# A rewritten two-layer expert kernel: sorted tokens in layer one, unpadded sorted routed rows in layer two

## What was changed

It is a new kernel of the same function. In layer one the tokens are sorted by expert before anything else: VectorE and TensorE compute each token's place, the list is inverted, and GpSimd gathers x in sorted order in 8 indirect transfers. A pair is a tile of 128 sorted tokens and an expert that has tokens in it; 11 pairs cover all. Each pair is computed in plain float32 and added to its tile under a mask; its weights are copied by a transfer at a register address. Layer two does the same with the 2,048 routed rows: 16 full tiles and 31 pairs, with no padding. 16 gathers bring the rows, ScalarE copies a pair's up weights at a register address, the down weights are read in place at a register address by the matmul, pairs accumulate in the SBUF buffer Y, and 16 scatters, each after the last pair that its tile can have, put Y to `routed`. The result is stored by 8 indirect scatters, as the tokens are still in sorted order.

The diff, cut to its core. The old stages that it removes stand in the listing above. Not shown are the constants, the transposes (as before), and the routing, which now takes all 8 tiles of tokens at once. Pair n is tile n - e of expert e. NP1 is 11, NP2 31, NR 16, NW1 4, NW2 3, SD_EARLY 4, LN1_GROUPS (0,2), (2,5), (5,8), LN2_GROUPS (0,4), (4,8).

```diff
--- before.py
+++ after.py
-        XThi = sb("XThi", [P, KB, TOKENS], F32R)
-        XTlo = sb("XTlo", [P, KB, TOKENS], F32R)
-                    split_product(H[n % 4][:], [(WThi[:, e, kb, w], WTlo[:, e, kb, w],
-                                                 XThi[:, kb, cw], XTlo[:, kb, cw]) for kb in range(KB)]
-                                  ).then_inc(h_ready, 1)
-            pool.wait_ge(copied, NT)
...
-                    pool.indirect_dma_start(
-                        slots, bass.IndirectOffsetOnAxis(ap=spot_i[:, k, t:t + 1], axis=0),
...
+        def pair_experts(engine, e_reg, n0, n1, last_tile, last_expert):
+            values = nc.values_load_multi_w_load_instructions(
+                e_reg[0:1, n0:n1], engines=[engine], min_val=0, max_val=last_expert,
...
+                for j, v in enumerate(values)]
...
+            sp.wait_ge(pairs1_ready, 1)
+            e = pair_experts(mybir.EngineType.SP, e_reg1, 0, NP1, NT - 1, E1 - 1)
+            sp.wait_ge(w_saved, E1)
+            for n in range(NP1):
+                if n >= NW1:
+                    sp.wait_ge(y_ready, n - NW1 + 1)
+                sp.dma_start(W1[:, n % NW1, :], WT[:, bass.ds(e[n] * (KB * F1), KB * F1)]
+                             ).then_inc(w1_in[n % NW1], 16)
+            for c, (t0, t1) in enumerate(LN2_GROUPS):
+                for t in range(t0, t1):
+                    sp.wait_ge(normed2[t], 1)
+                sp.dma_start(table_t[:, t0:t1, :], XN[:, t0:t1, :]).then_inc(table_out, 16)
+            sp.wait_ge(y_out, 16 * NR)
+            for t in range(NT):
+                sp.dma_start(back[:, t, :], routed_t[:, t, :]).then_inc(back_in[t], 16)
+            sp.wait_ge(out_done, 16 * NT)
...
+            pool.wait_ge(tokens_ready, 1)
+            for t in range(NT):
+                pool.indirect_dma_start(
+                    X[:, t * D:(t + 1) * D], None, x_rows,
+                    bass.IndirectOffsetOnAxis(ap=token_of[:, t:t + 1], axis=0),
+                    bounds_check=TOKENS - 1, oob_is_err=False).then_inc(x_in[t], 16)
+            pool.memset(Y[:], 0.0).then_inc(y_zero, 1)
+            pool.wait_ge(table_out, 16 * len(LN2_GROUPS))
+            pool.wait_ge(rows_ready, 1)
+            for r in range(NR):
+                pool.indirect_dma_start(
+                    XS[:, r, :], None, table,
+                    bass.IndirectOffsetOnAxis(ap=source[:, r:r + 1], axis=0),
+                    bounds_check=TOKENS - 1, oob_is_err=False).then_inc(xs_in[r], 16)
+            for r in range(NR):
+                pool.wait_ge(y_free, Y_SLOTS + r + E2)
+                pool.indirect_dma_start(
+                    routed, bass.IndirectOffsetOnAxis(ap=dest[:, r:r + 1], axis=0),
+                    Y[:, r * D:(r + 1) * D], None, bounds_check=ROWS - 1, oob_is_err=False).then_inc(y_out, 16)
+            for t in range(NT):
+                pool.wait_ge(out_ready, t + 1)
+                pool.indirect_dma_start(
+                    out_rows, bass.IndirectOffsetOnAxis(ap=token_of[:, t:t + 1], axis=0),
+                    X[:, t * D:(t + 1) * D], None, bounds_check=TOKENS - 1, oob_is_err=False).then_inc(out_done, 16)
+            def place_tokens():
+                pe.wait_ge(consts, CONSTS)
+                pe.wait_ge(counted1, 1)
+                pe.matmul(BASE1, before[:], row_counts[:, 1:E1 + 1], start=True, stop=False)
+                pe.matmul(BASE1, upto[:], row_counts[:, 0:E1], start=False, stop=True).then_inc(based1, 1)
+                pe.matmul(START1, ones[:], row_counts[:, 1:E1], start=True, stop=True).then_inc(started1, 1)
+            def invert_tokens():
+                pe.wait_ge(what1_ready, 1)
+                for j in range(NT):
+                    pe.wait_ge(lanes1_ready, 1 + j // CT)
+                    last = pe.matmul(INV1, at_lane1[:, j, :], what1[:, j, :, :].rearrange("p h c -> p (h c)"),
+                                     start=(j == 0), stop=(j == NT - 1))
+                last.then_inc(inverted1, 1)
...
+            def hidden(n, e):
+                pe.wait_ge(w1_in[n % NW1], 16 * (n // NW1 + 1))
+                pe.wait_ge(xt_saved, min(n, NT - 1) + 1)
+                if n < 2:
+                    pe.wait_ge(w_saved, E1)
+                else:
+                    pe.wait_ge(h_free, n - 1)
+                for b in range(2):
+                    for kb in range(KB):
+                        last = pe.matmul(H[n % 2][:, b * P:(b + 1) * P],
+                                         W1[:, n % NW1, kb * F1 + b * P:kb * F1 + (b + 1) * P],
+                                         XT[:, bass.ds(n * D - e * D + kb * P, P)],
+                                         start=(kb == 0), stop=(kb == KB - 1))
+                last.then_inc(h_ready, 1)
+            def project(n):
+                pe.wait_ge(g_ready, n + 1)
+                if n >= 2:
+                    pe.wait_ge(y_free, n - 1)
+                for b in range(2):
+                    last = pe.matmul(YB[n % 2][:, 0:D], G[:, n % 2, b * P:(b + 1) * P],
+                                     W1[:, n % NW1, b * F1:(b + 1) * F1], start=(b == 0), stop=(b == 1))
+                last.then_inc(y_ready, 1)
...
+            def slot_up(n, e):
+                use = H_SLOTS + n
+                pe.wait_ge(w2_picked, n + 1)
+                pe.wait_ge(xt_saved, 2 * NT + min(n, NR - 1) + 1)
+                pe.wait_ge(h_free, use - 1)
+                for kb in range(KB):
+                    last = pe.matmul(H[use % 2][:, 0:P], W2[:, n % NW2, kb * F2:(kb + 1) * F2],
+                                     XST[:, bass.ds(n * D - e * D + kb * P, P)], start=(kb == 0), stop=(kb == KB - 1))
+                last.then_inc(h_ready, 1)
+            def slot_down(n, e):
+                use = Y_SLOTS + n
+                pe.wait_ge(a_ready, n + 1)
+                pe.wait_ge(y_free, use - 1)
+                pe.matmul(YB[use % 2][:, 0:D], AT[:, n % 2, :], WD[:, bass.ds(e * D, D)],
+                          start=True, stop=True).then_inc(y_ready, 1)
...
+            shared_down_tile(0)
+            shared_down_tile(1)
+            invert_rows()
+            for t in range(2, SD_EARLY):
+                shared_down_tile(t)
+            pe.wait_ge(wd_in, 16)
+            pe.wait_ge(pairs2_ready, 1)
+            e = pair_experts(mybir.EngineType.PE, e_reg2, 0, NP2, NR - 1, E2 - 1)
+            transpose_slots(0)
+            transpose_slots(1)
+            for n in range(NP2 + 1):
+                if n < NP2:
+                    slot_up(n, e[n])
+                if n:
+                    slot_down(n - 1, e[n - 1])
+                if n + 2 < NR:
+                    transpose_slots(n + 2)
+            for t in range(SD_EARLY, NT):
+                shared_down_tile(t)
...
+            def slot_relu(n):
+                use = H_SLOTS + n
+                act.wait_ge(h_ready, use + 1)
+                if n >= 2:
+                    act.wait_ge(a_ready, n - 1)
+                nc.scalar.activation(R[:, n % 2, :], H[use % 2][:, 0:P], ACT.Relu).then_inc(h_free, 1)
+            def pick(n, e):
+                if n >= NW2:
+                    act.wait_ge(h_ready, H_SLOTS + n - NW2 + 1)
+                nc.scalar.activation(W2[:, n % NW2, :], WU[:, bass.ds(e * (KB * F2), KB * F2)], ACT.Copy
+                                     ).then_inc(w2_picked, 1)
...
+            for m in range(3, 2 * SB):
+                shared_act(m)
+            act.wait_ge(wu_in, 16)
+            act.wait_ge(pairs2_ready, 1)
+            e = pair_experts(mybir.EngineType.Activation, e_reg2, 0, NP2, NR - 1, E2 - 1)
+            pick(0, e[0])
+            pick(1, e[1])
+            save_slots(0)
+            save_slots(1)
+            for n in range(NP2):
+                slot_relu(n)
+                if n + 2 < NR:
+                    save_slots(n + 2)
+                if n + 2 < NP2:
+                    pick(n + 2, e[n + 2])
...
+            def place_tokens():
+                dve.wait_ge(consts, CONSTS)
+                dve.wait_ge(ids_in, 16)
+                link(V.tensor_tensor(below[:, 1:E1, :], ids[:].unsqueeze(1).broadcast_to([P, E1 - 1, NT]),
+                                     thresholds[:].unsqueeze(2).broadcast_to([P, E1 - 1, NT]), ALU.is_lt))
+                with nc.allow_low_precision(reason="counts up to 8"):
+                    V.tensor_reduce(row_counts[:], below[:], AXX, ALU.add).then_inc(counted1, 1)
...
+                V.tensor_tensor(what1[:], at_tile1[:].unsqueeze(3).broadcast_to([P, NT, NT, 2]),
+                                parts1[:].unsqueeze(2).broadcast_to([P, NT, NT, 2]), ALU.mult).then_inc(what1_ready, 1)
+                for j in range(0, NT, CT):
+                    V.tensor_tensor(at_lane1[:, j:j + CT, :], lane[:].unsqueeze(1).broadcast_to([P, CT, P]),
+                                    lo1[:, j:j + CT].unsqueeze(2).broadcast_to([P, CT, P]), ALU.is_equal
+                                    ).then_inc(lanes1_ready, 1)
```

(237 more changed lines are left out.)

1233 lines of the change are left out of this document (381 added, 852 removed).

## What the kernel has to compute

```python
def layer_one(h, ids, W):                  # W: 4 x 256 x 256, used three times
    expert_ids = minimum(clip(ids, 0, 12499) // 3125, 3)
    for e in range(4):
        g, u = silu(h @ W[e].T), h @ W[e].T
        y = (g * u) @ W[e].T
        out = where(expert_ids == e, y, out)
    return out

def layer_two(h, router_w, e_bias, w_up, w_down, shared_up, shared_down):
    scores = sigmoid(h @ router_w.T)       # 16 experts in 4 groups
    # s = scores + e_bias; the 2 groups whose two best s sum highest stay, the rest is 0;
    # the 2 best experts of what is left are the token's; weights = their scores / sum
    h1 = einsum('th,ehi->tei', h, w_up)    # 256 -> 128
    a = relu(h1)**2 * combine[:, :, None]  # combine: the weights, 0 where not chosen
    routed = einsum('tei,eih->th', a, w_down)
    return routed + relu(h @ shared_up)**2 @ shared_down    # 256 -> 512 -> 256

x = x + layer_one(layernorm(x), token_ids, ctx)
x = x + layer_two(layernorm(x), ...)
```

## Baseline

| | |
|---|---|
| time, median of 3 (lowest to highest) | 169.22 us (168.29 to 169.22) |
| the profiled execution's own time | 168.97 us |
| its span, first to last instruction | 167.2 us |
| busy: TensorE, VectorE, ScalarE, GpSimd | 127.5, 116.8, 82.9, 57.9 us |
| mean granted TensorE clock | 0.928 of full speed |
| 0 to 8.5 us | loads, constants |
| 8.5 to 60.3 us | layer one |
| 60.3 to 79.6 us | normalization, routing |
| 79.6 to 99.0 us | scatter into `slots`, shared network beside it |
| 99 to 155 us | 31 tiles of layer two |
| 155 to 167.2 us | last scatter, read back, add, store |

### One profiled run, no edit

One profiled execution on the slowest core, in us unless ns is written; L12 is line 12 of the kernel. 1 busy time (PEld: TensorE's weight loads), 2 busy tenths in 40 slices (PEclk: granted clock), 3 DMA queues, 4 the chain that ended last, 5 costly groups with the idle time before them and its releaser, 6 DMA issues.

```text
span 167.2 us, 3023 instructions
## 1 busy us (share of the span) xinstructions
PE 127.5 (76%) x670; PEld 104.1 (62%) x670; DVE 116.8 (70%) x431; ACT 82.9 (50%) x194; POOL 57.9 (35%) x81
## 2 busy tenths in 40 slices
PE   0099999999999975578899969892999759992000
PEld 0097888888888864446578847692877448880000
DVE  0978989897699998797997322571878365995244
ACT  1279987777756223423954000583657446873000
POOL 6052004000000021200577771062677626777300
PEclk9999999999999999956999999999999978998555
DMA  4999990899200000000132223564375524633674
GB/s 159 339 337 295 311 322 6 268 323 311 80 0 0 0 4 0 2 0 0 51 111 97 95 95 105 147 156 136 101 172 184 151 80 158 161 71 85 198 240 168
DMA packets 16269, 23.07 MB, mean 138 GB/s; under 512 B 2311, under 2 KB 11935, under 8 KB 16257
## 3 DMA queue, kind: packets, MB, share of 16 engines
q1 hardware_dynamic: 10912, 12.75, 26.7%
q0 software_dynamic: 3264, 8.32, 14.8%
q10 hardware_dynamic: 2080, 1.86, 3.4%
HBM read 13.56 MB, written 11.32 MB: 149 GB/s over the span
## 4 chain that ended last, share of the span: by engine, by line
PE 43%; DMA 17%; issue 12%; DVE 10%; POOL 6%; DVEq 5%; ACT 4%; POOLq 1%; ACTq 1%; SPq 0%
PE H L412 15%; PE YT L454 13%; DMA routed<-ctx_raw,dest 9%; DVEq L1156 4%; DMA ctx_raw<-in_ctx 4%; POOL slots L352 4%; PE YT L625 3%; DMA rows<-routed 2%; PE misc L538 2%; PE H L615 2%; DMA slots<-rows,spot_i 2%; PE misc L388 2%; POOL routed L362 2%; DVE XTlo L898 1%; PE misc L467 1%
## 5 line engine op out<-in xcount | busy, mean ns | idle before, releaser
L362 POOL DMA_INDIRECT routed<-ctx_raw,dest x31 | 30.8, 994 | 24.5 <-ACT ctx_raw L807 11.2
L615 PE MATMUL H<-XST,ctx_raw 128*128 128x128 f32 x124 | 20.2, 286 | 5.6 <-issue 2.9
L807 ACT ACTIVATE ctx_raw<-YT,meta 128x256 f32<-128x256 f32 x31 | 14.7, 474 | 14.2 <-DMA routed<-ctx_raw,dest 8.6
L615 PEld LDWEIGHTS H<-XST,ctx_raw 128*128 128x128 f32 x124 | 16.8, 196 | 7.4 <-ACT XST L791 4.1
L625 PE MATMUL YT<-ctx_raw,AT 128*128 128x256 f32 x62 | 20.5, 414 | 0.8 <-DVE AT L1145 0.8
L352 POOL DMA_INDIRECT slots<-rows,spot_i x16 | 16.0, 1002 | 13.7 <-DVE spot_i L1056 9.1
L791 ACT ACTIVATE XST<-misc 128x256 f32<-128x256 f32 x31 | 11.6, 377 | 15.4 <-PE misc L604 15.4
L343 POOL COPY rows<-rows 128x256 f32<-128x256 f32 x8 | 2.8, 397 | 39.1 <-DVE rows L856 32.4
L681 ACT ACTIVATE sg<-H 128x512 f32<-128x512 f32 x24 | 14.3, 596 | 4.2 <-PE H L412 3.7
L1165 DVE COPY ctx_raw<-WU 128x256 f32 x31 | 9.7, 315 | 8.0 <-issue 8.0
L1145 DVE TENSOR_TENSOR AT<-R 128x128 f32<-128x128 f32 x31 | 9.1, 294 | 8.1 <-ACT R L798 6.7
(11 more groups left out here) (166 smaller groups left out, 281.6 us busy)
## 6 DMA issues: line engine op xcount, KB each, us to landing
slots<-pad_row POOLq DMA_DIRECT2D x1, 3999.0 KB, 16.8
XS<-slots SPq DMA_DIRECT2D x31, 129.0 KB, 2.5
WD<-in_L_ffn_w_down SPq DMA_DIRECT2D x1, 2048.0 KB, 22.4
rows<-routed SPq DMA_DIRECT2D x8, 256.0 KB, 2.7
ctx_raw<-in_ctx ACTq DMA_DIRECT2D x2, 512.0 KB, 8.3
X<-in_x SPq DMA_DIRECT2D x1, 512.0 KB, 5.7
su_raw<-in_L_ffn_shared_up SPq DMA_DIRECT2D x1, 512.0 KB, 7.8
sd_raw<-in_L_ffn_shared_down SPq DMA_DIRECT2D x1, 512.0 KB, 10.3
```

Of the source, the lines that this page charges most:

```text
L362: pool.indirect_dma_start(routed, bass.IndirectOffsetOnAxis(ap=dest[:, b:b + 1], axis=0), Y[:, b, :], None, bounds_check=K2 * TOKENS - 1, ...
L615: last = pe.matmul(H[k % 2][:, 0:P], WU_now[:, k % 2, kb * F2:(kb + 1) * F2], XST[:, k % 2, kb * P:(kb + 1) * P], start=(kb == 0), stop=(k ...
L807: nc.scalar.activation(Y[:, k % NXS, :], YT[k % 2][:, 0:D], ACT.Copy, scale=meta[:, bass.ds(2 * n, 1)].bitcast(F32)).then_inc(y_saved, 1)
```

## On the chip

Change in run time: +1.4%.

The changed kernel takes 171.57 us (median of 4, 170.48 to 173.95) against 168.99 us before (median of 4): the ratio is 1.014, 95% interval 1.008 to 1.020. It is slower by 1.4%, where 159 us had been forecast. Executions of one kernel spread by up to 3% (the kernel before by 167.28 to 172.38 us beside the last two experiments), so every median here is of all executions, and every ratio is of those within 1.5% of the fastest of their kernel. The profiled execution took 171.34 us and has a span of 169.6 us.

A forecast was written before the change was run, and what follows sets the result against it. TensorE was taken to bound the old layer one; the new chain ran layer one to 51 us, first pair 93, pairs 132, read back 141, end 155, plus 2 and 2: 159 us, 8 in 10 between 149 and 174.

The forecast's parts named there:

- Layer one ends at 51 us: Layer one: sort, eight gathers and landing, then eleven pairs with three normalizations between the first; ends at 51 us, not 60.
- From layer one to the first product of layer two, 42 us: Routing, shared products, inversion place rows at 75 us; gathers and the longer register load put the first pair at 93.
- The pairs, 39 us: Layer two: a pair costs TensorE 1.1 us, VectorE about 1.0, with addresses 1.25; 31 pairs end at 132 us.
- the surcharge for register addresses: Layer two's pairs: register addresses raise a pair from 1.1 us of TensorE to 1.25.
- Scatters keep up: Scatters of Y, 1.3 us each, are hidden behind pairs; only the last one's 1.3 + 3.3 us stands free.
- a tail of 23 us: After the pairs at 132 us: read back ends at 141, then adds, eight output scatters and landing end at 155.
- The way to the other side: TensorE's clock halves where it works thinly; pairs need 1.7 us in layer two, 3 in layer one: some 180 us; slower 0.17.

The follow-up runs named there:

- the last two experiments: Against the changed kernel: plain SyncE transfers replace the 16 scatters of Y, 166.59 us; plain SyncE stores replace the 8 output scatters, 168.69 us.

## Review

### Why the prediction was wrong

**The main cause.** The change makes TensorE's work 20 us smaller and the middle of the kernel 17.6 us shorter (from the end of layer one to the last down product: 91.7 us before, 74.1 after), and gives back 4.4 us in layer one and 15.6 in the tail: +2.4 us of span, 171.57 against 168.99 us measured. In layer one ScalarE is held for 5.54 us by issuing the 2 MB load of w_down, while VectorE and TensorE wait for its next normalization. With the two loads issued by SyncE at a free moment layer one ended 7.0 us earlier, and with GpSimd's memset of Y moved too, which had held VectorE for 4 us, 9.6 earlier; the kernel then took 163.57 us, 8.0 less and faster than the kernel before (169.29 us beside it). Without the two holds the change is a gain of 3% instead of a loss; the long tail is why it is not more.

**Layer one ends at 51 us: this step failed, by 13.7 us.** The forecast span of 155 us was missed by 14.6: layer one was 13.7 longer, the tail 7.8, and the two stages between them 6.9 shorter. The pair was sized well: 1.7 us forecast, 1.77 measured at the full clock; behind the gap, at a granted clock of 0.56, it took 3.4. Left out was that the issue of a large load takes time on the engine that issues it. Also left out was that a memset by GpSimd can hold a VectorE instruction: 4.19 us for one that takes 0.16. Moving both gave 55.1 us. The last 4 us were not separated further. By the forecast's terms (12 us of sort, 10 of gathers, 3.3 to land) all tiles are there at 25.5 us; in the trace with both moved the last of them was normalized at 30.6, and VectorE's first addition, which waits for all eight, began at 30.8. A normalization between the pairs took another 3 us of VectorE.

**The issue was the cause, not the traffic.** With the same two loads issued by GpSimd at 23 us, ScalarE free, layer one ended at 59.6 us instead of 64.7. With them late it ended at 57.7. So at least 5.1 of the 7.0 us are the hold. Most of the other 1.9 was not traffic either: a VectorE instruction beside GpSimd's issuing of the first load lasted 1.42 us instead of 0.17. The traffic may still cost something: in the trace with plain stores of the output, the loads on ScalarE, TensorE waited 1.6 us for a weight copy that took 6.67. The Trainium skill, page "DMA: Bandwidth & Descriptors", section "Issuing engines are not separate DMA queues", says that DMAs on several engines save only the issue time, "usually small relative to the DMA itself". The trace has 5.54 us of issue for a load that lands after 16.3, and what it costs depends on what else that engine has to do.

**VectorE beside the memset.** The instruction that began before the memset ended with it, at 23.2 us, and with the memset elsewhere the line never lasted over 0.31 us. The Trainium skill, page "SBUF — State Buffer", section "Who interferes with whom", says that VectorE in a two-port mode and GpSimd exclude each other for a whole instruction, and that whoever issues first has the ports. The trace agrees on the common end (23.2 us). It does not show the mode, nor the order: the held instruction is recorded as begun 0.7 us ahead of the memset. With the memset moved alone the kernel took 171.14 us: layer one ended 1.9 us earlier, and no gain was left when routing placed its rows, after a lower clock in the shared blocks.

**From layer one to the first product of layer two, 42 us: near in sum (39.4).** The forecast had 24 us until the rows are placed and 18 from there to the first pair; measured were 26.4 (the first gather starts when its source rows are known, at 91.1 us) and 13.0. In the second part two terms offset in part: loading 31 register values, forecast at 8.4 us, took 2.16 on VectorE, and TensorE's own load, 2.6 us, ran beside its shared tiles; two of these tiles took 5.65 us at a granted clock of 0.65, where four took 7.16 at the full one. The time per value was taken from a loop in which 13 values cost 3.54 us; it did not carry over.

**The pairs, 39 us: 34.7.** They ran at 1.1 to 1.3 us with transposes and 1.0 without; the surcharge for register addresses was too high.

**"Scatters keep up", and a tail of 23 us: this step failed, 30.8 us.** A tile of Y can be scattered only after the last pair that it can have, so the first scatter started behind the 16th of 31 pairs, at 126.85 us. From there a scatter takes GpSimd 1.28 us and a pair 0.98, so a backlog grew: the last scatter was issued 7.3 us behind the last product, and landed 4.5 us later: 11.9 us where 4.6 had been forecast. The read back took 6.8 instead of 4.5, the rest 12.1 instead of 14. With plain transfers in their place the tail was 23.0 us; with plain stores of the output 25.0. Both leave their rows in sorted order, so they show what the stage costs and are no finished kernels; they were not run together. The kernel before ends in 15.2 us because it reads back and stores its first tiles while the later ones are still being scattered (its read backs are issued from 147.3 us on, its last tile lands at 158.7). The changed kernel waits for all 16 scatters before it reads the first row; that this waiting is the rest of the difference was read from the traces and not tried.

**The way to the other side** had the clock right in kind: a granted clock of 0.56 behind the gap in layer one and 0.65 before the pairs. It had the pairs wrong, which were not slow.

### What to carry to other kernels

Give each engine's queue the issue time of its loads, and place a large load on an engine that nobody waits for at that moment; here 5.5 us of issue on ScalarE cost at least 5 us of the stage. When a rewrite removes work in the middle, cost the two ends apart: sorted storage adds an indirect transfer of 1.28 us per tile at the start and at the end, and a wait for all tiles gives up the overlap that the old end had. With two delays in one chain, move each alone and both together: here the shorter one alone changed the time by less than the spread, and on top of the other it took another 2.6 us from the stage and 4 from the median. Before a gain is read from one trace, look at the same stage in other traces of the same program.

### What the runs showed of the hardware

- Issuing two loads of 2 MB: the first took 0.83 us on ScalarE, the one right behind it 5.54. On SyncE it was 0.81 and 5.31, on GpSimd 1.78 and 1.24.
- The same work at the same place can run at different clocks. The last five blocks of the shared network's up product took 8.68 us at a granted clock of 1.00 in the changed kernel's trace and 10.38 at 0.84 in another whose program is the same up to there; over the other five traces it was 10.03 to 11.21, whether they were reached earlier or later. With the two big loads issued late the 7 us ahead of them had a clock of 0.86, though TensorE was busy for 5.76 of the 7 us; what decides it was not found.
- VectorE can be held by GpSimd: a tiny instruction lasted 4.28 us (4.19 of them in the chain) beside a memset of 3.53 us, where it takes 0.16, and another 1.42 instead of 0.17 beside GpSimd's issuing of a 2 MB load. The first went away with the memset; the second was seen in one trace only.
- An indirect transfer of 128 rows of 1 KB costs 0.97 to 1.0 us of GpSimd plus 0.30 between two, for gathers and scatters alike.
